# Routing batch by batch, with expert blocks started before the last batches are routed

## What was changed

The one routing stage and its program block are gone. Each batch is routed in the pass two behind its own (and the last two between expert blocks): VectorE's operations for its 16 logits per partition stand in steps 4 to 7, TensorE's prefix matmul in step 7, the exponential on GpSimd, and four indirect DMAs write each token's row number, destination and two scales into the list of its expert in DRAM. The 39 blocks are numbered in three phases: 13 blocks once five batches are routed, 8 once seven are, 18 at the end; before each phase VectorE works out which list rows a block takes, and SyncE loads one small tile per block from the lists. The first three gathers are issued in the last pass. Two operations of the normalisation move from VectorE to ScalarE.

The diff, cut to its core (most of the rest moves the stages' code into functions of one program block, with buffers placed anew):

```diff
+    PHASES = [(0, 13, 5), (13, 21, 7), (21, NBLK, NB)]
...
+    place_dram = nc.dram_tensor("placed_rows", [NROW, 4], F32).ap()
...
+        def load_table(sp, phase):
+
+            first, end, batches = PHASES[phase]
+            sp.wait_ge(table_ready, phase + 1)
+            sp.wait_ge(routed, 16 * TOPK * TB * batches)
+
+            def load(j, done):
+                row = sp.value_load(src_i[0:1, bass.ds(j, 1)], min_val=0, max_val=NROW - P)
+                sp.dma_start(tab[:, bass.ds(j * 4, 4)], place_dram[bass.ds(row, P), :]).then_inc(done, 16)
+            if phase == 0:
+                for j in range(UNR):
+                    load(j, tab_first)
+                first = UNR
+            with sp.Fori(first, end) as j:
+                load(j, tab_in)
...
+        def place_rows(pool, held, g):
...
+            pool.wait_ge(placed, g + 1)
+            nc.gpsimd.tensor_scalar(vals_i[:, :, 2:4], vals_i[:, :, 2:4], S, None, ALU.add).then_inc(pool_route, 1)
+            hold(pool, held, pool_route, g + 1, (consts, 10))
+            for a in range(TOPK * TB):
+                nc.gpsimd.indirect_dma_start(place_dram, bass.IndirectOffsetOnAxis(
+                    ap=pos_i[:, a:a + 1], axis=0), vals[:, a, :], None).then_inc(routed, 16)
+            pool.wait_ge(routed, (g + 1) * 16 * TOPK * TB)
...
+                g = i - 1
+                lk = linker(pool, pool_link, g * POOL_LINKS)
+                gate_power(pool, g)
+                add_residual(pool, g)
+                if not (isinstance(i, int) and i == 1):
+                    route_power(pool, g - 1)
+                norm_root(pool, g, lk)
+                if isinstance(i, int) and i == NB - 1:
+                    pool.wait_ge(tab_first, 16 * UNR)
+                    pool.wait_ge(xn_stored, 16 * PHASES[0][2])
+                    pool.wait_ge(up_done, (NB - 1) * NP + PAIRS)
+                    for u in range(UNR):
+                        gather(u)
+                norm_affine(pool, g, lk)
+                if not (isinstance(i, int) and i == 1):
+                    place_rows(pool, held, g - 1)
+            iteration(1)
+            with pool.Fori(2, NB - 1) as i:
+                iteration(i)
...
+        def route_dve(dve, step, g, lk):
+            v = nc.vector
...
+            def pick(r):
+                top = gate4[:, r * TB:(r + 1) * TB]
+                lk(v.tensor_reduce(top, p_te, AX, ALU.max))
+                lk(v.tensor_tensor(eq_te, p_te, over_e(top), ALU.is_equal))
+                lk(v.tensor_tensor(eq_te, eq_te, rev, ALU.mult))
+                lk(v.tensor_reduce(k2, eq_te, AX, ALU.max))
+                lk(v.tensor_tensor(oh2[:, r], rev, over_e(k2), ALU.is_equal))
...
+            if step == "place":
+                dve.wait_ge(prefix_done, g + 1)
+                lk(v.tensor_tensor(pos_te, pP.rearrange("p (t e) -> p t e", e=E),
+                                   ecap[:, 0:E].unsqueeze(1).to_broadcast([P, TB, E]), ALU.add))
+                lk(v.tensor_tensor(at2, oh2, pos_te.unsqueeze(1).to_broadcast([P, TOPK, TB, E]), ALU.mult))
+                lk(v.tensor_reduce(pos4.rearrange("p (r t) -> p r t", r=TOPK), at2, AX, ALU.add))
+                lk(v.tensor_copy(pos_i, pos4))
+                lk(v.tensor_scalar(vals[:, :, 0], gate4, 1.0 / (SN * SE), None, ALU.mult))
+                v.tensor_tensor(seen[:, 0:E], seen[:, E:2 * E], M_h[:, E:2 * E], ALU.add).then_inc(base_done, 1)
+                v.tensor_scalar(vals[:, :, 1], gate4, SHE / (SN * SE), None, ALU.mult).then_inc(placed, 1)
+
...
+        def table_dve(dve, step, phase, lk):
...
+                v.tensor_scalar(src_i[:, first:end], exp_f, val_e[:, 0:1], None, ALU.add).then_inc(table_ready, 1)
...
+                    if not first:
+                        if p in SLOTS_OF_LAST:
+                            gate_dve(dve, held, SLOTS_OF_LAST[p], i - 1, lk)
+                        if last and p == NP - 1:
+                            first_split()
+                        if p in ROUTE_STEPS and not second:
+                            route_dve(dve, ROUTE_STEPS[p], i - 2, rl)
+                    if last and p in TABLE_STEPS:
+                        table_dve(dve, TABLE_STEPS[p], 0, tl)
...
+            SLOTS_OF_LAST = {2: 1, 3: 2, 6: 5}
+            TABLE_STEPS = {0: "read", 1: "counts", 3: "blocks"}
+            ROUTE_STEPS = {4: "logits", 5: "first", 6: "second", 7: "place"}
...
+            if step == "prefix":
+                pe.wait_ge(mask_done, g + 1)
+                nc.tensor.matmul(pP, upper_h[:, :], M_h, start=True, stop=False, skip_group_check=True)
+                nc.tensor.matmul(pP, ones_h[:, :], seen, start=False, stop=True,
+                                 skip_group_check=True).then_inc(prefix_done, 1)
+            if step == "count":
+                pe.wait_ge(base_done, g + 1)
+                nc.tensor.matmul(pC, ones_h[:, :], seen[:, 0:E], start=True, stop=True,
+                                 skip_group_check=True).then_inc(count_done, 1)
...
-                SLOTS_OF_LAST = {2: 1, 3: 2, 6: 5, 7: 6}
...
-                GATE_BEFORE = {1: "transpose", 3: "logits"}
...
-                for a in range(0, NA, ACH):
-                    part = slice(a, a + ACH)
-                    shape = [P, ACH, NBLK]
-                    lk(v.tensor_tensor(blk_vals[:, part, 2, :], iota_row[:, 0:NBLK].unsqueeze(1).to_broadcast(shape),
-                                       blk_f[:, part].unsqueeze(2).to_broadcast(shape), ALU.is_equal))
-                    v.tensor_tensor(blk_vals[:, part, 0, :], blk_vals[:, part, 2, :],
-                                    dest_f[:, part].unsqueeze(2).to_broadcast(shape), ALU.mult)
-                    v.tensor_tensor(blk_vals[:, part, 1, :], blk_vals[:, part, 2, :],
-                                    sm[:, 64:64 + NA][:, part].unsqueeze(2).to_broadcast(shape), ALU.mult)
-                    shape = [P, ACH, P]
-                    v.tensor_tensor(onehot_slot[:, part, :], iota_row[:, :].unsqueeze(1).to_broadcast(shape),
...
-                for a in range(NA):
-                    if a % ACH == 0:
-                        pe.wait_ge(slots_done, a // ACH + 1)
-                    last = nc.tensor.matmul(pR[:, 0:3 * NBLK], onehot_slot[:, a, :],
-                                            blk_vals[:, a].rearrange("p v j -> p (v j)"),
-                                            start=(a == 0), stop=(a == NA - 1))
-                last.then_inc(table_done, 1)
...
+            GATE_BEFORE = {1: "transpose", 3: "logits", 7: "prefix"}
...
+            with pe.Fori(2, NB - 1) as i:
+                iteration(i)
+            iteration(NB - 1)
+            down(NB - 1, NP - 2)
+            first_rows()
+            down(NB - 1, NP - 1)
...
+            def gather_shown(j):
+                if j >= UNR:
+                    pool.wait_ge(xt_done, j - UNR + 1)
+                if j == PHASES[0][1]:
+                    pool.wait_ge(xn_stored, 16 * PHASES[1][2])
+                    pool.wait_ge(tab_in, 16 * (PHASES[1][1] - UNR))
+                if j == UNR:
+                    pool.wait_ge(tab_in, 16 * (PHASES[0][1] - UNR))
+                if j == PHASES[1][1]:
+                    pool.wait_ge(xn_stored, 16 * PHASES[2][2])
+                    pool.wait_ge(tab_in, 16 * (NBLK - UNR))
...
+            g = NB - 1
+            for j in range(SHOWN):
+                gather_shown(j + UNR)
+                if j == 2:
+                    gate_power(pool, g)
+                if j == 3:
+                    add_residual(pool, g)
+                    route_power(pool, g - 1)
+                if j == 5:
+                    norm_root(pool, g, lk)
+                if j == 6:
+                    norm_affine(pool, g, lk)
+                if j == 7:
+                    place_rows(pool, held, g - 1)
+                if j == 12:
+                    route_power(pool, g)
+                if j == 15:
+                    place_rows(pool, held, g)
+                scatter_shown(j)
+            I0 = SHOWN // UNR
...
+            for j in range(SHOWN):
+                block(j)
+                if j == 1:
+                    turned_out(act, NB - 2)
+                if j == 6:
+                    normalise(act, NB - 1)
+                if j == 10:
+                    turned_out(act, NB - 1)
...
+            store_xn = cond_sp(sp)
+            sp.wait_ge(dn_done, NB * NP)
             with sp.Fori(0, NB) as b:
                 n = sp.value_load(itC[0:1, bass.ds(b, 1)], min_val=0, max_val=NL - 1)
...
+            sp.wait_ge(conv_lo, NB * NCONV)
...
             sp.dma_start(b1_sb, b1T).then_inc(ffn1_in, 16)
+            store_xn(NB - 1)
+            load_table(sp, 1)
             sp.dma_start(b2_sb, b2.partition_broadcast(P)).then_inc(ffn1_in, 16)
+            load_table(sp, 2)
+            sp.wait_ge(res_stored, 16 * NB)
             for b in range(NB):
...
+            for j in range(SHOWN):
+                block(j // UNR, j % UNR, first=(j == 0))
```

(210 more changed lines are left out.)

1027 lines of the change are left out of this document (421 added, 606 removed).

## The computation

```python
def _L0_cond_ref(x, label, ...):            # x: 8 batches x 256 tokens x 256
    share = (gelu(x @ sWi0) * (x @ sWi1)) @ sWo
    expert = (gelu(x @ Wi0[label]) * (x @ Wi1[label])) @ Wo[label]
    w = softmax(relu(concat(expert[:, 0], share[:, 0]) @ g0) @ g1)
    return expert * w[0] + share * w[1]

def _L0_ffn_ref(x, ...):
    xf = layernorm(x).reshape(2048, 256)
    probs = clip(softmax(clip(xf @ router_w.T)))
    topk_p, topk_i = top_k(probs, 2)        # dense_gate holds topk_p at topk_i
    for e in range(8):
        gate, up = split((xf * dense_gate[:, e:e+1]) @ gate_up_w[e].T)
        out += (silu(gate) * up) @ down_w[e].T
    return x + out

x = x + _L0_ffn_ref(_L0_cond_ref(x))
x = x + _L1_ffn_ref(_L1_cond_ref(x))        # adapters, then a quantised feed-forward layer
```

## The kernel as it stood

| what | before |
| --- | --- |
| median of 3 runs | 613.27 us (611.55 to 615.27) |
| profiled execution: its time, its span | 618.93 us, 616.9 us |
| PE busy | 575.3 us (93%) |
| DVE busy | 428.3 us (69%) |
| ACT busy | 288.6 us (47%) |
| POOL busy | 166.2 us (27%) |
| hardware-issued DMA, share of 16 engines | 30.7% |

### One profiled run, no edit

The page is one execution under the profiler, slowest core; times in us unless marked ns, Lnnn a source line. Parts: engine busy times, 40 slices in busy tenths (PEclk is TensorE's granted clock), DMA queues, the critical chain, the costliest instruction groups (busy, mean ns, idle before and its releaser), DMA issues. The chain is left out here.

```text
span 616.9 us, 13081 instructions
## 1 busy us (share of the span) xinstructions
PE 575.3 (93%) x4239; PEld 426.1 (69%) x4240; DVE 428.3 (69%) x759; ACT 288.6 (47%) x429; POOL 166.2 (27%) x252
## 2 busy tenths in 40 slices
PE   7899999999999999997868998999999997997993
PEld 4788889888888888884454665666666664563362
DVE  2969998888888888886682443444545662478994
ACT  3866764655464645652102332333333333286952
POOL 1000121212030201214003553545555542642001
PEclk9999999999999999997999998999999999598999
DMA  7894354453636355421002347111111113500004
GB/s 251 305 334 152 106 170 156 155 201 110 206 109 221 136 174 183 136 102 41 27 1 62 88 153 238 60 60 60 51 60 60 61 44 111 186 2 0 1 1 137
DMA packets 51852, 72.60 MB, mean 118 GB/s; under 512 B 9140, under 2 KB 42292, under 8 KB 51828
## 3 DMA queue, kind: packets, MB, share of 16 engines
q1 hardware_dynamic: 48084, 62.05, 30.7%
q0 software_dynamic: 3744, 10.23, 5.1%
HBM read 60.86 MB, written 11.40 MB: 117 GB/s over the span
## 5 line engine op out<-in xcount | busy, mean ns | idle before, releaser
L635 PE MATMUL psum_half<-xt_area,ffn_area 128*128 (+1 forms) x512 | 139.6, 273 | 1.9 <-DVE ffn_area L498 1.4
L637 PE MATMUL psum_half<-xt_area,ffn_area 128*128 (+1 forms) x512 | 139.5, 273 | 0.0
L636 PE MATMUL psum_half<-xt_area,ffn_area 128*128 (+1 forms) x512 | 139.5, 273 | 0.0
L462 ACT ACTIVATE gelu_g<-psum_half 128x512 f32<-128x512 f32 x64 | 38.1, 596 | 87.9 <-PE psum_half L637 87.8
L658 PE MATMUL psum_half<-ffn_area,hid_hl 128*128 128x256 f16 x256 | 69.8, 273 | 1.1 <-DVE hid_hl L578 1.1
L661 PE MATMUL psum_half<-ffn_area,hid_hl 128*128 128x256 f16 x256 | 69.8, 273 | 0.0
L660 PE MATMUL psum_half<-ffn_area,hid_hl 128*128 128x256 f16 x256 | 69.8, 273 | 0.0
L587 DVE SCALAR_TENSOR_TENSOR ffn_area<-stage,ffn_area 128x1024 f16<-128x1024 f32 x46 | 62.4, 1373 | 3.9 <-ACT ffn_area L475 3.0
L1114 DVE SCALAR_TENSOR_TENSOR hid<-psum_half,xb_sb,gelu_g 128x512 f32<-128x512 f32 x39 | 29.3, 751 | 47.8 <-PE psum_half L1175 47.6
L1173 PE MATMUL psum_half<-moe_area,S_out 128*128 x156 | 59.1, 379 | 1.0 <-DVE S_out L1099 1.0
L1174 PE MATMUL psum_half<-moe_area,S_out 128*128 x156 | 59.1, 379 | 0.0
(11 more groups left out here) (231 smaller groups left out, 1109.7 us busy)
## 6 DMA issues: line engine op xcount, KB each, us to landing
stage<-in_Wi SPq DMA_DIRECT2D x16, 1024.0 KB, 4.9
stage<-in_guT SPq DMA_DIRECT2D x8, 1024.0 KB, 5.0
stage<-in_Wo SPq DMA_DIRECT2D x7, 1024.0 KB, 6.4
ffn_area<-moe_rows SPq DMA_DIRECT2D x16, 256.0 KB, 4.0
xt_area<-in_dnT SPq DMA_DIRECT2D x6, 512.0 KB, 7.2
xb_sb<-in_x SPq DMA_DIRECT2D x8, 256.0 KB, 2.7
residual_rows<-xb_sb SPq DMA_DIRECT2D x8, 256.0 KB, 7.1
xn_rows<-XN SPq DMA_DIRECT2D x8, 256.0 KB, 7.3
```

The lines of the kernel that those rows point to most:

```text
L635: nc.tensor.matmul(o, wh[:, k, f], XTh[:, k, tok], start=(k == 0), stop=False)
L636: nc.tensor.matmul(o, wh[:, k, f], XTl[:, k, tok], start=False, stop=False)
L637: last = nc.tensor.matmul(o, wl[:, k, f], XTh[:, k, tok], start=False, stop=(k == KD - 1))
```

## On the chip

Run time went up by 6.6%.

The changed kernel takes 653.91 us (median of 4 runs, 652.59 to 656.53) against 614.27 us in the runs beside it: a ratio of 1.0664 (95% interval 1.0613 to 1.0715). It is slower by 39.6 us, where 10.7 us had been forecast, and outside the range. The profiled execution has a span of 653.0 us; PE is busy for 560.0 us (86%), DVE 454.0 (70%), ACT 297.0 (45%), POOL 226.2 (35%).

The account below looks back on a forecast made before the run. TensorE was taken to set the pace in both stages, mostly waiting between them. Sum: 613.3 - 46 + 12.5 + 18 + 28 = 625.8 us; predicted 624 us, range 598 to 641.

Parts of the forecast that it names:

- taken off between the stages, less what stays at the junction: Between passes and blocks: about 46 us of mostly TensorE waiting leave the path; 2.5 us stay at the junction.
- conditioned passes: Step 7's prefix matmul waits for VectorE's late mask from step 6: 3 us in each of six passes, 18 in all.
- blocks: tile loads and second phase: In the blocks: stalls of about 22 us for the last phase's tiles and about 6 for the second phase, 28 together.
- blocks: gate work and VectorE delays: Between blocks: some 6 us of TensorE's gate work return, and 4 us go in VectorE delays.
- The tiles: Last phase: 18 one-by-one SyncE loads at 1.5 us, 27 us plus gather against about 12 of block work; stall about 22.
- The second phase: In the blocks: the second phase's tile loads, queued behind the adapter loads, add about 6 us.

## Afterwards

### Why the forecast had the side right and the size wrong

The main cause: the routing put on VectorE made five conditioned passes 39.9 to 41.1 us long instead of 33.83 (34.5 us together, 37.1 us in all up to the last pass's last gelu), and the 18 list tiles that SyncE loads one by one held the blocks up for another 29.7 us, against 40.2 us that were saved between the stages.

| step (us) | forecast | measured |
| --- | --- | --- |
| taken off between the stages, less what stays at the junction | -43.5 | -40.2 |
| conditioned passes | +18 | +37.1 |
| blocks: tile loads and second phase | +28 | +36.5 (29.7 + 6.8) |
| blocks: gate work and VectorE delays (measured: the remainder) | +10 | +8.2 |
| behind the blocks | 0 | -5.4 |

The measured column adds to the 36.1 us by which the two profiled spans differ. The medians differ by 39.6: the profiled execution of the kernel before was itself 4.7 us above its median, that of the changed kernel 0.9 us.

**The passes: the step that failed.** The forecast set 5.5 us of new VectorE operations, less 1.4 moved to ScalarE, against under 5 us of VectorE's idle time in a pass, and found them absorbed, but for 3 us a pass in which TensorE, in its program order, would wait for the mask that VectorE finishes late. That wait came as forecast: 20.2 us in six passes, 3.1 to 3.5 each. But the pass grew by 7.2 us, not 3, and taking TensorE's program order away was worth the least of it. The runs split the 7.2 us, in this order:

- 2.4 us are the clock, which the forecast had not priced. After each such wait in the passes TensorE's matmuls ran at half rate for 3.2 to 5.1 us (starts 0.21 us apart instead of 0.11), and the granted clock of the stretch was 0.90. With constant matmuls in the wait the clock stayed at 1.00 and the pass took 38.6 us.
- 0.2 us are TensorE's program order. With the prefix matmuls moved out of the wait the pass took 38.36 us: TensorE then waited for VectorE at other places.
- 2.8 us are GpSimd. Three small VectorE operations a pass took 1.06 to 1.20 us, where their like take 0.2, because each began while a GpSimd operation of 512 columns ran and ended with it. With those GpSimd operations cut to 2 columns, in the kernel with the prefix moved and the tiles signalled in threes, the three took 0.2 us and the pass fell from 38.36 to 35.5 us.
- The rest, 1.7 us (35.5 - 33.83), is what remains of the growth with these out of the way. Tiny operations do cost their time: five left out (the softmax's normalisation) took 1.05 us off the pass, 0.2 each.

So the new operations were not absorbed. It was VectorE's longer program that TensorE waited for, wherever the prefix stood. With the prefix moved alone five passes gained 13.3 us and the kernel 8.3: the last pass, with a new wait of 4.8 us for VectorE, gave 5.0 back.

**The tiles: right in kind, too small.** The forecast had the blocks wait about 22 us for the last phase's 18 tiles; they waited 29.7 us. It took 1.5 us a tile from a gap of 1.19 us at the turn of SyncE's loop and an issue of 0.40 us, which add to 1.59; the trace after has 1.7 us, 29.4 us for 18. TensorE waited 27.6 us for the gather of block 21. With the tiles signalled in threes, still loaded one by one, this wait was gone and the kernel took 627.0 us, 27.0 us less (two runs, 623.0 and 630.9).

**The second phase: right number, wrong cause.** About 6 us were forecast for tiles queued behind SyncE's adapter loads. A gap of 6.8 us came (11.4 us from one block to the next instead of 4.6), but at block 11, ahead of the second phase's first block, 13: GpSimd waited 4.9 us for its own list writes to land before it issued the next gather, and signalling the tiles in threes left the gap as it was. The DMA engines were 92% busy when these writes were issued, just behind SyncE's loads of the second layer's weights, and 7% busy at the last batch's writes, for which GpSimd waited only 1.4 us. SyncE's traffic is thus a likely cause, and its tile loads are not; this was not tried.

**Between the stages: right, slightly too much.** 40.2 us instead of 43.5 went away.

**With both waits removed** (prefix moved, tiles in threes) the kernel took 615.0 us, 1.002 of before (0.9984 to 1.0057): the 40.1 us gained between the stages in its trace had been given back, 27.9 us ahead of the last gelu and 12.5 us in the blocks. With GpSimd's three operations cut down as well it took 594.9 us (0.9689 of before), which leaves out part of the computation and shows only where the time was.

Open: the stretch behind the blocks was 5.4 us shorter, with the same layer computed in it; among the kernels run here it varied from 102 to 109 us, and by 4 us between two whose code differs only in five small VectorE operations of the routing; what makes the difference was not tried.

### What to carry to other kernels

Work moved into another engine's idle time is free only if that engine is not then the one others wait for: compare its whole program per pass, not only its busy time, with the period, and count each tiny linked operation from start to start. A wait of TensorE can cost a second time, by matmuls at half rate behind it (2.4 us a pass here); look for that, and for long GpSimd operations beside small VectorE ones. A counter that is waited for only when all of a phase's transfers are in turns a slow chain of small loads into a stall; a signal for every three gave about 27 us here.

### What the runs showed of the hardware that was not expected

Three VectorE operations that take 0.2 us took 1.06 to 1.20 us when they began during a GpSimd operation of 1.27 us, and ended 0.02 to 0.06 us after it; a VectorE reduction (0.19 us) that began beside the same GpSimd operations was not held. The long ones were two `tensor_tensor` with both inputs in SBUF and a cast; cutting the GpSimd operations to 2 columns brought them to 0.17 to 0.19 us.

The Trainium skill's page "SBUF — State Buffer", section "Who interferes with whom", has this as a rule: VectorE and GpSimd share one pair of ports under an exclusive lock, VectorE's operations with two SBUF inputs (beside a GpSimd operation that reads SBUF) and its copies and casts may need it, and the one that comes later blocks until the other's instruction has ended, while a `tensor_reduce` never does. By this rule, the trace agrees: the held operations and the reduction of 0.19 us fall on the sides that the page names. One pair in the trace after does not fit it:

```profile
184.50 2.91 POOL L456 TENSOR_TENSOR book<-tiny,book 128x16 f32<-128x16 f32 x1
...
185.72 0.69 DVE L783 TENSOR_TENSOR hid_hl<-hid,hid_hl 128x512 f16<-128x512 f32 x1 [0.69 <-ACT hid_hl L601]
```

GpSimd's exponential works on 16 columns, reads SBUF and takes 2.91 us; a VectorE `tensor_tensor` with both inputs in SBUF ran beside it in six passes in its usual 0.69 us and ended 1.0 us before it. So a long GpSimd operation did not hold VectorE merely by being long; why this one did not was not tried.

Behind each wait of 3.4 us in the passes TensorE's matmuls ran at its lower clock level, for 4.9 us in the one shown; with constant matmuls in the wait, or with the waits of up to 1.8 us that the moved prefix left in a pass, the granted clock stayed at 1.00.
